# The normalised rows are split into fp16 halves first and turned by DMA transposes instead of by TensorE

### Which function is being tuned?

```python
def xattn(q, k, v):                     # per batch: q = layernorm(x), k = v = ctx, each [256, 512]
    scaled = einsum('bsd,bse->bde', q, k) / sqrt(512)
    attn = softmax(scaled, axis=1)
    return einsum('bde,bse->bsd', attn, v)

def ffn(x, gate_up_packed, gate_up_scales, down_packed, down_scales):
    w_gu, w_down = dequant_fp4(...), dequant_fp4(...)   # [2816, 512] and [512, 1408], a scale per 128 inputs
    gate, up = split(x @ w_gu.T)                        # 1408 each
    y = (silu(gate) * up) @ w_down.T
    return y / sqrt(mean(y * y, axis=-1) + 1e-6)

x = x + xattn(layernorm(x), ctx, ctx)                   # "x2"
x = x + ffn(layernorm(x), ...)                          # "Xn2" is layernorm(x2)
```

### Which lines change?

turn_xn2 of TensorE, xT_high of ScalarE and split_xT of VectorE are gone. Instead ScalarE copies Xn2 to fp16 as it lies (xn2_high), GpSimd subtracts for the low half (xn2_low), and SyncE issues a DMA transpose for each row tile and half (128 x 512 fp16, eight per macro) into one of two buffers of xT_hi and xT_lo. The first group sum of a macro waits until all eight have landed. The rotation of the three psG banks has no turns in it any more. The orders of all four engines are new; at the end of a macro, TensorE's and GpSimd's are shown below.

```diff
-        xT_hi = sb("xT_hi", [P, G, MACRO_ROWS], F16)
-        xT_lo = sb("xT_lo", [P, G, MACRO_ROWS], F16)
+        xn2_hi = sb("xn2_hi", [P, RT, D], F16)
+        xn2_lo = sb("xn2_lo", [P, RT, D], F16)
+        xT_hi = [sb(f"xT_hi{i}", [P, G, MACRO_ROWS], F16) for i in range(2)]
+        xT_lo = [sb(f"xT_lo{i}", [P, G, MACRO_ROWS], F16) for i in range(2)]
...
+            def turn_xn2(a, b):
+
+                if later(a - 1):
+                    sp.wait_ge(group_sums, (a - 1) * GROUP_SUMS)
+                for j in range(J):
+                    rt = J * b + j
+                    sp.wait_ge(xn2_hi_done, a * RT + rt + 1)
+                    sp.dma_start_transpose(xT_hi[a % 2][:, :, rt * P:(rt + 1) * P], xn2_hi[:, rt, :]).then_inc(xT_landed, 16)
+                    sp.wait_ge(xn2_lo_done, a * RT + rt + 1)
+                    sp.dma_start_transpose(xT_lo[a % 2][:, :, rt * P:(rt + 1) * P], xn2_lo[:, rt, :]).then_inc(xT_landed, 16)
+
             def next_loads(a):
                 for b in range(2):
-                    sp.wait_ge(x2_done, a * RT + J * (b + 1))
-                    load_x(a + 1, b)
-                sp.wait_ge(xn2_turned, a * G + G)
-                for b in range(2):
-                    load_ctx(a + 1, b)
+                    if a < MACROS - 1:
+                        sp.wait_ge(x2_done, a * RT + J * (b + 1))
+                        load_x(a + 1, b)
+                    turn_xn2(a, b)
+                    if a < MACROS - 1:
+                        sp.wait_ge(xn2_lo_done, a * RT + J * (b + 1))
+                        load_ctx(a + 1, b)
...
-            def turn_xn2(a):
-
-                pe.wait_ge(xn2_done, a * RT + RT)
-                for k in range(G):
-                    if k < G - 1 and not is_first(a):
-                        if k == 1:
-                            pe.wait_ge(even_scaled, a * HALF_SUMS)
-                        else:
-                            pe.wait_ge(odd_scaled, a * HALF_SUMS - 1 + k // 2)
-                    for rt in range(RT):
-                        last = nc.tensor.transpose(turn_bank(a, k)[:, rt * P:(rt + 1) * P],
-                                                   ctx_sb[rt // J][:, rt % J, k * P:(k + 1) * P], ident32[:, :])
-                    last.then_inc(xn2_turned, 1)
-
             def group_sum(m, t, n):
 
                 k, g = n // G, n % G
-                if t > 0 or n > 2:
-                    released = t * 2 * G + n - 3
+                released = m * GROUP_SUMS + t * 2 * G + n - 3
+                if later(released + 1):
                     if released % 2 == 0:
-                        pe.wait_ge(even_scaled, m * HALF_SUMS + released // 2 + 1)
+                        pe.wait_ge(even_scaled, released // 2 + 1)
                     else:
-                        pe.wait_ge(odd_scaled, m * HALF_SUMS + (released + 1) // 2)
-                if t == 0 and k == 0:
-                    pe.wait_ge(xT_lo_done, m * G + g + 1)
+                        pe.wait_ge(odd_scaled, (released + 1) // 2)
+                if t == 0 and n == 0:
+                    pe.wait_ge(xT_landed, (m + 1) * RT * 32)
                 if is_first(m) and t == 0 and n == 0:
                     pe.wait_ge(gu_copied, 2 * T)
                 w = gateupT[:, g, k, t * P:(t + 1) * P]
-                nc.tensor.matmul(sum_bank(m, t, n)[:, :], w, xT_hi[:, g, :], start=True, stop=False)
-                nc.tensor.matmul(sum_bank(m, t, n)[:, :], w, xT_lo[:, g, :], start=False, stop=True).then_inc(group_sums, 1)
+                nc.tensor.matmul(sum_bank(m, t, n)[:, :], w, xT_hi[m % 2][:, g, :], start=True, stop=False)
+                nc.tensor.matmul(sum_bank(m, t, n)[:, :], w, xT_lo[m % 2][:, g, :], start=False, stop=True).then_inc(group_sums, 1)
...
             def ffn(m, attend):
                 first = is_first(m)
+                if not first:
+                    down(m - 1, 9, 0)
+                    down(m - 1, 9, 1)
+                    down(m - 1, 9, 2)
                 group_sum(m, 0, 0)
-                if not first:
-                    down(m - 1, 9, 0)
                 group_sum(m, 0, 1)
                 group_sum(m, 0, 2)
                 group_sum(m, 0, 3)
-                if not first:
-                    down(m - 1, 9, 1)
                 group_sum(m, 0, 4)
-                if not first:
-                    down(m - 1, 9, 2)
...
+                group_sum(m, 10, 2)
+                group_sum(m, 10, 3)
                 if attend:
                     mix(m + 1, 1, 1, 0)
                     mix(m + 1, 1, 1, 1)
-                group_sum(m, 10, 2)
-                group_sum(m, 10, 3)
-                if attend:
                     mix(m + 1, 1, 1, 2)
                     mix(m + 1, 1, 1, 3)
+                down(m, 7, 0)
+                down(m, 7, 1)
                 down(m, 7, 2)
+                group_sum(m, 10, 4)
                 down(m, 7, 3)
-                group_sum(m, 10, 4)
                 group_sum(m, 10, 5)
                 group_sum(m, 10, 6)
+                group_sum(m, 10, 7)
                 down(m, 8, 0)
-                group_sum(m, 10, 7)
                 down(m, 8, 1)
                 down(m, 8, 2)
-                if attend:
-                    turn_xn2(m + 1)
                 down(m, 8, 3)
...
-            def split_xT(a):
-                for k in range(G):
-                    dve.wait_ge(xT_hi_done, a * G + k + 1)
-                    nc.vector.tensor_tensor(xT_lo[:, k, :], turn_bank(a, k)[:, :], xT_hi[:, k, :],
-                                            ALU.subtract).then_inc(xT_lo_done, 1)
...
-            def xT_high(a):
-                for k in range(G):
-                    act.wait_ge(xn2_turned, a * G + k + 1)
-                    nc.scalar.activation(xT_hi[:, k, :], turn_bank(a, k)[:, :], ACT.Copy).then_inc(xT_hi_done, 1)
+            def xn2_high(a, b, j):
+                rt = J * b + j
+                act.wait_ge(xn2_done, a * RT + rt + 1)
+                if later(a):
+                    act.wait_ge(xT_landed, a * RT * 32)
+                nc.scalar.activation(xn2_hi[:, rt, :], ctx_sb[b][:, j, :], ACT.Copy).then_inc(xn2_hi_done, 1)
...
+            def xn2_low(a, b, j):
+                rt = J * b + j
+                pool.wait_ge(xn2_hi_done, a * RT + rt + 1)
+                nc.gpsimd.tensor_tensor(xn2_lo[:, rt, :], ctx_sb[b][:, j, :], xn2_hi[:, rt, :],
+                                        ALU.subtract).then_inc(xn2_lo_done, 1)
...
                 add_parts(m, 10, 0)
+                if attend:
+                    rstd_2(m + 1, 1)
+                    xn2_low(m + 1, 1, 0)
+                    xn2_low(m + 1, 1, 1)
                 h_low(m, 9)
-                if attend:
-                    rstd_2(m + 1, 1)
                 add_parts(m, 10, 1)
```

More of the change, by code:

```diff
@@ L332, in _ @@
                 next_loads(m + 1)
-            for m in (MACROS - 2, MACROS - 1):
-                store(m - 1)
-                copy_x2(m)
+            store(MACROS - 3)
+            copy_x2(MACROS - 2)
+            next_loads(MACROS - 1)
+            store(MACROS - 2)
+            copy_x2(MACROS - 1)
             for rt in range(RT):
@@ L511, in ffn @@
                     down(m - 1, 10, 0)
+                    down(m - 1, 10, 1)
                 group_sum(m, 1, 3)
                 group_sum(m, 1, 4)
+                if not first:
+                    down(m - 1, 10, 2)
                 group_sum(m, 1, 5)
+                group_sum(m, 1, 6)
                 if not first:
-                    down(m - 1, 10, 1)
-                group_sum(m, 1, 6)
+                    down(m - 1, 10, 3)
                 group_sum(m, 1, 7)
                 group_sum(m, 2, 0)
-                if not first:
-                    down(m - 1, 10, 2)
                 group_sum(m, 2, 1)
-                if not first:
-                    down(m - 1, 10, 3)
+                if attend:
+                    scores(m + 1, 0, 0)
                 group_sum(m, 2, 2)
@@ L527, in ffn @@
                 group_sum(m, 2, 4)
-                if attend:
-                    scores(m + 1, 0, 0)
+                down(m, 0, 0)
                 group_sum(m, 2, 5)
                 group_sum(m, 2, 6)
+                if attend:
+                    scores(m + 1, 0, 1)
+                down(m, 0, 1)
                 group_sum(m, 2, 7)
                 group_sum(m, 3, 0)
+                group_sum(m, 3, 1)
+                down(m, 0, 2)
                 if attend:
-                    scores(m + 1, 0, 1)
-                group_sum(m, 3, 1)
-                down(m, 0, 0)
+                    scores(m + 1, 0, 2)
                 group_sum(m, 3, 2)
                 group_sum(m, 3, 3)
-                if attend:
-                    scores(m + 1, 0, 2)
-                down(m, 0, 1)
+                down(m, 0, 3)
                 group_sum(m, 3, 4)
                 group_sum(m, 3, 5)
-                down(m, 0, 2)
                 group_sum(m, 3, 6)
@@ L548, in ffn @@
```

(167 more changed lines are left out.)

253 lines of the change are left out of this document (119 added, 134 removed).

### Where does the old version spend its time?

The page is one execution under the profiler, slowest core; times in us unless marked ns, Lnnn a source line. Parts: engine busy times, 40 slices in busy tenths (PEclk is TensorE's granted clock), DMA queues, the critical chain, the costliest instruction groups (busy, mean ns, idle before and its releaser), DMA issues.

```text
span 817.8 us, 11549 instructions
## 1 busy us (share of the span) xinstructions
PE 782.0 (96%) x3625; PEld 489.7 (60%) x3625; DVE 615.1 (75%) x1017; ACT 527.2 (64%) x1010; POOL 574.0 (70%) x456
## 2 busy tenths in 40 slices
PE   3778999999999999999999999999999999999997
PEld 2553666646666566656666566665666566664554
DVE  6488767797678966788677876689677886777774
ACT  2866757477575866577574875658665785647563
POOL 4856776488766977578665877659775786655665
PEclk9999999999999999999999999999999999999999
DMA  5012000202002110022001120021100220000201
GB/s 157 2 52 103 1 27 1 77 2 103 27 0 78 52 52 26 4 75 103 27 1 37 41 103 27 1 77 43 62 27 0 78 103 1 0 2 1 103 1 52
DMA packets 17670, 35.41 MB, mean 43 GB/s; under 512 B 3774, under 2 KB 4297, under 8 KB 16585
## 3 DMA queue, kind: packets, MB, share of 16 engines
q1 hardware_dynamic: 17609, 34.67, 11.8%
HBM read 17.89 MB, written 8.39 MB: 32 GB/s over the span
## 4 chain that ended last, share of the span: by engine, by line
PE 88%; DVE 5%; ACT 2%; POOL 2%; issue 2%; DMA 1%; POOLq 0%; SPq 0%; ACTq 0%; DVEq 0%
PE psG L432 18%; PE psG L433 17%; PE psD L350 10%; PE psD L348 10%; PE psD L349 10%; PE psA L348 6%; PE psA L349 6%; PE psA L350 6%; PE psG L414 2%; PE psA L386 1%; DVE part_a L812 1%; POOL xn_lo L1401 1%; DVE work L748 1%; ACT gateupT L1200 1%; DVE bn L732 1%
## 5 line engine op out<-in xcount | busy, mean ns | idle before, releaser
L1424 POOL TENSOR_TENSOR gate_up<-part_a,part_b 128x512 f32<-128x512 f32 x176 | 248.6, 1413 | 161.0 <-DVE part_b L812 128.9
L432 PE MATMUL psG<-xT_hi,gateupT 128*128 128x512 f16 x704 | 270.7, 384 | 5.7 <-DVE part_a L812 3.5
L433 PE MATMUL psG<-xT_lo,gateupT 128*128 128x512 f16 x704 | 266.8, 379 | 0.0
L812 DVE SCALAR_TENSOR_TENSOR part_b<-psG,gu_scale,part_b 128x512 f32<-128x512 f32 x176 | 131.3, 746 | 71.6 <-ACT part_b L1172 63.2
L348 PE MATMUL psD<-down_hi,h_hi 128*128 128x512 f32 x352 | 182.2, 518 | 0.8 <-POOL h_lo L1429 0.5
L1172 ACT ACTIVATE part_a<-psG,gu_scale 128x512 f32<-128x512 f32 x176 | 120.4, 684 | 78.3 <-PE psG L433 65.4
L432 PEld LDWEIGHTS psG<-xT_hi,gateupT 128*128 128x128 f16 x704 | 68.1, 97 | 149.1 <-issue 75.8
L1172 ACT ACTIVATE part_b<-psG,gu_scale 128x512 f32<-128x512 f32 x176 | 120.1, 682 | 56.0 <-PE psG L433 55.1
L812 DVE SCALAR_TENSOR_TENSOR part_a<-psG,gu_scale,part_a 128x512 f32<-128x512 f32 x176 | 131.4, 746 | 29.1 <-ACT part_a L1172 14.6
L1429 POOL TENSOR_TENSOR h_lo<-h,h_hi 128x512 fp32r<-128x512 f32 x88 | 113.0, 1284 | 39.6 <-ACT h_hi L1184 39.6
L350 PE MATMUL psD<-down_lo,h_hi 128*128 128x512 f32 x352 | 139.1, 395 | 0.0
(11 more groups left out here) (103 smaller groups left out, 1135.0 us busy)
## 6 DMA issues: line engine op xcount, KB each, us to landing
x_sb<-in_x_dram SPq DMA_DIRECT2D x16, 512.0 KB, 3.5
ctx_sb<-in_ctx_dram SPq DMA_DIRECT2D x16, 512.0 KB, 4.1
x_cur<-x_new SPq DMA_DIRECT2D x8, 1024.0 KB, 4.5
out_dram<-x_cur SPq DMA_DIRECT2D x7, 1024.0 KB, 4.2
out_dram<-x_cur SPq DMA_DIRECT2D x4, 256.0 KB, 2.0
gu_words<-_ffn_gate_up_packed_dram SPq DMA_DIRECT2D x1, 704.0 KB, 7.6
dn_words<-n_L_ffn_down_packed_dram SPq DMA_DIRECT2D x1, 352.0 KB, 5.6
gu_scale_rows<-_ffn_gate_up_scales_dram SPq DMA_DIRECT2D x1, 22.0 KB
```

What stands on the lines that cost most here:

```text
L432: nc.tensor.matmul(sum_bank(m, t, n)[:, :], w, xT_hi[:, g, :], start=True, stop=False)
L433: nc.tensor.matmul(sum_bank(m, t, n)[:, :], w, xT_lo[:, g, :], start=False, stop=True).then_inc(group_sums, 1)
L812: nc.vector.scalar_tensor_tensor(out=part, in0=sum_bank(m, t, n)[:, :], scalar=gu_scale[:, g, k, t:t + 1], in1=part, op0=ALU.mult, op1=ALU ...
L1424: nc.gpsimd.tensor_tensor(gate_up[:, k, :], part_a[:, k, :], part_b[:, k, :], ALU.add).then_inc(gate_up_done, 1)
```

### How long did it take before?

| | before |
|---|---|
| device time, median of 3 runs | 818.67 us (817.76 to 819.29) |
| profiled execution, its own time | 819.57 us |
| its span | 817.8 us |
| TensorE busy | 782.0 us (96%) |
| VectorE, ScalarE, GpSimd busy | 615.1, 527.2, 574.0 us |
| TensorE busy in the first 62 us | 37.8 us |
| TensorE busy from 158 to 638 us (five macros) | 477.9 of 480 us |
| TensorE busy from 638 to 733 us (one macro) | 94.8 of 95 us |
| TensorE busy in the last 80 us | 73.5 us |
| TensorE's share of the chain that ended last | 88% |
| granted TensorE clock, mean | 0.997 |

### What happened to the run time?

Change in run time: +0.82%.

| | before | after |
|---|---|---|
| device time, median | 818.98 us (817.76 to 820.14, 4 runs) | 826.62 us (823.94 to 826.97, 4 runs) |
| span of the profiled execution | 817.8 us | 825.2 us |
| TensorE busy | 782.0 us | 773.3 us |
| GpSimd busy | 574.0 us | 615.4 us |
| first group sum of macro 0 starts at | 65.03 us | 72.05 us |

The ratio of the times is 1.0082 (95% interval 1.0062 to 1.0102): slower by 0.8%.

The account below looks back on a forecast made before the run. TensorE was taken to bound the kernel: 1.97 us out at each macro's end less a 1.3 us wait keeps some 0.7 us, 5 us over seven ends, plus at most 3 us at the start, giving 811 us, range 802 to 836.

Parts of the forecast that it names:

- TensorE bounds the kernel: From 158 to 638 us TensorE was said to set the pace, busy 477.9 of 480 us.
- 1.97 us out at each end: At each macro's end TensorE's transposes, 1.53 us for twelve and 0.44 us for four, go: 15.8 us at most over eight.
- 1.3 us back at each end: At a macro's end TensorE asks down(9) for h_lo at 734.9, GpSimd makes it at 736.2: a wait of about 1.3 us.
- The rival of the prediction: At macro ends, transposes at 2 us each in a row land 4.6 us late: 840 us; slower was given 0.32.
- Up to 3 us won at the start: At the start, with 3.75 us of waiting and 2.69 us of transposes, a gain of 3 us at most.
- the longer chain: At the start, the longer way to the turned tiles was to eat the rest of the gain beyond 3 us.
- The orders elsewhere change little: Away from macro ends and start, the new orders were to change little, as TensorE is full; no size given.

### Why was the prediction wrong?

The prediction was 811 us, faster; measured were 826.6 against 819.0, slower. It had TensorE bound by its own work, 1.97 us of transposes taken out at each macro's end, 1.3 us of that given back to a wait, 0.7 us kept over seven ends (5 us), and up to 3 us won at the start.

**The main cause.** TensorE's transposes were short work on a full engine; what replaces them is a longer way from the last mix product of the attention to the first group sum of the next macro: statistics, rstd, normalisation, fp16 copy on ScalarE, subtraction on GpSimd, four transposes through SyncE's queue, landing. It takes 11.3 us at every macro end, and TensorE has 41 products, 9.4 us of work, to put there. The macros came 95.63 us apart before and 95.62 us apart after. With the copies, subtractions and transposes left out of the new kernel from macro 2 on, they came 93.74 us apart and the time was 811.1 us (one run, beside 821.0 of the kernel before); that is the 1.9 us per macro which the new way gives back. At the start of the kernel the same way has nothing to hide behind and costs more than it saves: with the start in the old order and only the new way in it, all was on the old schedule at 60.6 us, and the first group sum still came at 71.1 instead of 65.0 us. The loss at the start is most of the slowdown: 7.0 of 7.4 us between the profiled executions of the two kernels, and 4.2 of 4.5 us in an execution of the new kernel with only one scaling of ScalarE moved (span 822.3 us, first group sum at 69.21).

**TensorE bounds the kernel: right, with a limit.** The old kernel, with its transposes, rounding and splitting left out from macro 2 on, had its macros 94.29 us apart, 1.34 us less and not 1.97 less. In the old orders TensorE got two thirds of the time that it was freed of; the missing 0.6 us lie in the first 12 us of each macro, in short waits of which the longest, 0.23 us, is for a group sum that VectorE had yet to scale.

**1.97 us out at each end: right.** The new kernel without the new way's work gives 1.9 us (95.62 to 93.74 us).

**1.3 us back at each end: mis-sized, and this is the first step that failed.** 1.9 us came back. The prediction had one wait, for h_lo, which GpSimd makes after the two subtractions, and let the last transpose land 2 us after its data, at the moment that it is needed. It had those data 7.3 us after the end of the last mix product, and they came at 7.1 (740.27 against 733.15): the steps up to there were right, the rest of the way was not. Three queues were tight. ScalarE scaled a group sum behind the two copies, and TensorE waited 1.6 us for that PSUM bank; the prediction did not look at ScalarE's order. With that scaling put ahead of the copies, the wait for h_lo did come, 0.9 us, and 0.5 us for the last transpose behind it; the macros stayed 95.63 us apart and the time 827.0 us. And the transposes came later than was reckoned, as SyncE's queue spends 1.25 us on each and four follow one another: the last went out 1.6 us after its data were there and landed 2.5 us on, 4.1 us where the prediction had 2. With two of the late transposes left out as well, the next macro started 94.94 us after the one before: 0.7 us kept, which is what the prediction had with its h_lo wait alone. So the queue and the landing are the term that it had too small. The rival of the prediction (transposes at 2 us each in a row, 840 us) had this mechanism with a price too high; at 1.25 us each it takes back the gain and no more.

**Up to 3 us won at the start: wrong in sign, and the largest error; 4 to 7 us were lost.** The prediction set the 3.75 us of waiting and 2.69 us of transposes there against "the longer chain" without adding that chain up. By the traces it is 11.4 us from the last mix product to the first group sum, against 8.2 before: 3.2 us more. The other 3.75 us of the profiled run are the last mix product itself, later by that much (60.62 against 56.87). The clock has a part in this: in the run with only ScalarE's scaling moved, whose start has the same order, the mix product came at 57.8, 0.9 us later than before, and the first group sum at 69.2 us; its clock record has 3.4 us at half clock from 26.8 us on, where the kernel after has 6.8 us at half clock from 26.3 us. Either way the new start idles more: TensorE waits 4.6 and 3.0 us before the first group sum, the granted clock falls to half, and the first 5.4 us of group sums run at 1.2 GHz. The kernel before is at half clock for 3.4 us there, the kernel after for 13.7 us. The Trainium skill, page "TensorE: Matmul & The Clock Gate", section "What's actually happening", says that the throttled clock is the default and that activity releases it; the trace agrees: it falls in the idle stretch that begins at 61.5 us and is full again at 77.5, amid group sums.

**The orders elsewhere change little: wrong in macro 3.** VectorE's 0.54 us normalisation and a GpSimd subtraction start 0.05 to 0.06 us apart there, the former takes 1.6 us, TensorE waits 0.9 us for the group sum that VectorE then scales late, and the macro is 1.2 us longer. With two of the transposes left out as well, or with one transpose for both halves, nearly every macro was in that phase and they came 96.2 to 96.7 us apart, so that these kernels took 826.0 and 825.7 us although no transpose was waited for at a macro's end. The Trainium skill, page "SBUF — State Buffer", section "SBUF: two separate sides", says that VectorE in some forms and GpSimd take a shared pair of ports as an exclusive lock for a whole instruction, and that the one that starts first gets it. The length agrees (0.54 us become 1.62 beside an operation of 1.27 us); the order does not, as by the trace VectorE's operation started 0.06 us ahead and was yet the one drawn out.

**What stays open.** Why the mix product of the start falls on two times, 57.8 and 60.6 us, with one order was not tried; the half clock near 26 us goes with it, but no run shows which brings the other. No run took the collision of VectorE and GpSimd away alone. The traces bear out its size within one kernel: with the new way's work left out, macro 3 has the collision and is 95.01 us long, where macros 1, 2, 5 and 6 have none and are 93.7 us, 1.3 us less. The kernel with one transpose for both halves is 2.6 us per macro above 93.7; 1.3 us of that lie between the last mix product and the next first group sum (10.93 against 9.65 us), mostly the 0.9 us for h_lo, and the other 1.3 us are as much as the collision. Why macro 3 falls into this phase is not shown.

### What carries over to other kernels?

Work that is taken from a full engine is worth its time only if what replaces it is no longer, from its first input to the first use, than the work that the engine has in between: add up the whole way through every queue, and the cost that each queue has per instruction. Before trusting such a change, leave the old work out of the old kernel and the new work out of the new one: here 94.3 and 93.7 us per macro, against 95.6 before, say what there is to win, and 95.6 with the new way in says that it takes it all. At the start of a kernel a chain has no other work over it and counts in full.

### What did the runs show of the hardware?

- A DMA transpose from SBUF to SBUF held SyncE's queue for 1.20 to 1.24 us at 128 x 512 fp16 and for 1.25 us at 128 x 1024 (medians; a few took up to 2.5 us): the queue's time hardly grew with the size. Landing after issue was 2.4 to 2.5 us and 3.2 us. The plain DMAs of the macros held the queue 0.4 to 0.6 us.
- The Trainium skill, page "VectorE: DVE Perf Modes", section "The three transpose paths", gives 390 ns for a 128 x 128 bf16 transpose on TensorE and 1309 ns by DMA. Here, in fp32, one transpose on TensorE lasts 0.27 us in the trace, and within a row of transposes one follows another after 0.12 us (1.97 us for 16); the DMA way takes 2.4 us for four of them, in fp16, in one instruction.
- A VectorE tensor_scalar of 0.54 us took 1.62 us when a GpSimd tensor_tensor started 0.06 us after it, and 0.59 us when it started 0.27 us after it. That shift of 0.2 us between two engines went with 1.3 us per macro.
